# Second layer of a graph attention kernel: the exponential in pieces of 2048 columns in place of 1024

### What is the reference?

```python
def _L1_gnn_ref(node_matrix, adjacency_matrix, W, a):
    h = jnp.einsum('nf,kfp->knp', node_matrix, W)
    a_src = a[:, :FP, 0]
    a_dst = a[:, FP:, 0]
    f1 = jnp.einsum('knp,kp->kn', h, a_src)
    f2 = jnp.einsum('knp,kp->kn', h, a_dst)
    e = jax.nn.leaky_relu(f2[:, :, None] + f1[:, None, :], negative_slope=ALPHA)
    e = jnp.where(adjacency_matrix[None, :, :] > 0, e, NEG_INF)
    att = jax.nn.softmax(e, axis=-1)
    out = jnp.einsum('knm,kmp->knp', att, h)
    return jnp.transpose(out, (1, 0, 2)).reshape(N, K * FP)
# x = x + _L0_gnn_ref(relu(layernorm(x)), x2, v, adj)
# x = x + _L1_gnn_ref(relu(layernorm(x)), adj, W, a)
```

### Which lines change?

With `EK, EW = 2, HALF` a row tile's exponential is two instructions of 2048 columns, and the semaphore `exp` counts 4 for a unit, not 8. ScalarE issues one at each of `b` = 1, 5, 9 and 13, where it issued one of 1024 columns at every odd `b`. TensorE waits for them ahead of turns 0 and 8, where it waited ahead of turns 0, 4, 8 and 12.

```diff
-    EK, EW = 4, N // 4
+    EK, EW = 2, HALF
...
-                if b % 4 == 0:
-                    pe.wait_ge(s["exp"], u.at(8, 5 + b // 4))
+                if b % 8 == 0:
+                    pe.wait_ge(s["exp"], u.at(2 * EK, EK + 1 + b // 8))
...
-                dve.wait_ge(s["exp"], u.at(8, 0))
+                dve.wait_ge(s["exp"], u.at(2 * EK, 0))
...
-                n += 3 - 2 * layer
-                return (1 + n // 4, n % 4)
+                n += 1
+                return (1 + n // EK, n % EK)
...
-                    if b % 2 == layer:
-                        exp(u, *tile_chunk(b // 2))
+                    if b % 4 == 1:
+                        exp(u, *tile_chunk(b // 4))
```

### What did one profiled run look like?

How to read it: one execution, slowest core, us unless ns; L and a number is a source line. 1 busy time by engine, 2 the same in 40 slices (tenths; PEclk the granted TensorE clock), 3 DMA queues, 4 the chain that set the end, 5 groups by cost and what they waited for, 6 DMA issues and landing times. The chain is left out here.

```text
span 5031.1 us, 142643 instructions
## 1 busy us (share of the span) xinstructions
PE 4798.8 (95%) x46338; PEld 2761.8 (55%) x46338; DVE 4659.2 (93%) x6610; ACT 3717.4 (74%) x5769; POOL 1242.4 (25%) x5139
## 2 busy tenths in 40 slices
PE   3899999999999999999976999999999999999999
PEld 1444444444444444444433666666666666666666
DVE  4899999999999999999867999999999999999997
ACT  2555556666666666666534999999999999999998
POOL 0555555555555555555400000000000000000000
PEclk7999999999999999999988999999999999999999
DMA  9777765333533335333134212231214111141110
GB/s 249 174 170 164 165 137 101 70 75 71 108 71 72 74 71 108 70 76 67 43 125 153 76 56 75 84 123 56 75 56 150 57 74 57 73 134 74 58 71 27
DMA packets 328008, 476.95 MB, mean 95 GB/s; under 512 B 95968, under 2 KB 211168, under 8 KB 309520
## 3 DMA queue, kind: packets, MB, share of 16 engines
q1 hardware_dynamic: 311056, 467.89, 35.1%
q10 hardware_dynamic: 16896, 8.39, 0.6%
HBM read 408.62 MB, written 67.57 MB: 95 GB/s over the span
## 5 line engine op out<-in xcount | busy, mean ns | idle before, releaser
L1413 ACT ACTIVATE b_z<-b_z,b_nm 128x1024 f32<-128x1024 f32 x1024 | 1167.7, 1142 | 687.4 <-POOLq L1211 687.3
L1358 DVE CUSTOM_DVE_ANT_0 b_z<-b_s_ps,b_mask 128x1024 f32<-128x1024 f32 x1024 | 1206.4, 1214 | 108.9 <-PE b_s_ps L1234 99.4
L947 ACT ACTIVATE d_z<-d_z,d_nm 128x1024 f32<-128x1024 f32 x1024 | 1186.6, 1159 | 26.8 <-DVE d_nm L875 26.8
L1234 PE MATMUL b_s_ps<-b_k,b_q 64*32 64x512 f32 x16384 | 1044.7, 606 | 78.6 <-DVE b_mx L1358 64.5
L968 ACT ACTIVATE d_pt<-d_t_ps 128x1024 f32<-128x1024 f32 x1024 | 1051.5, 1027 | 42.1 <-PE d_t_ps L688 42.1
L688 PE MATMUL d_t_ps<-ident,d_z 128*128 128x128 f32 x8192 | 1016.2, 277 | 0.4 <-ACT d_pt L968 0.4
L724 PE MATMUL d_o_ps<-d_pt,d_v 128*64 128x256 f32 x8192 | 997.4, 385 | 0.0
L688 PEld LDWEIGHTS d_t_ps<-ident,d_z 128*128 128x128 f32 x8192 | 886.5, 141 | 166.7 <-ACT d_z L947 77.9
L1368 DVE STREAM_TRANSPOSE b_z<-b_z 128x768 f32<-128x768 f32 x1024 | 939.0, 956 | 1.7 <-ACT b_z L1413 1.7
L821 DVE SCALAR_TENSOR_TENSOR d_z<-d_f_low,f,d_f_bc 128x2048 f32<-128x2048 f32 (+1 forms) x256 | 737.0, 2879 | 3.7 <-DMA d_f_low<-f 3.7
L842 DVE CUSTOM_DVE_ANT_0 d_z<-d_z,d_mask 128x2048 f32<-128x2048 f32 (+1 forms) x256 | 721.7, 2819 | 0.2 <-DVE d_z L821 0.2
(11 more groups left out here) (89 smaller groups left out, 3258.8 us busy)
## 6 DMA issues: line engine op xcount, KB each, us to landing
d_mask<-masks SPq DMA_DIRECT2D x128, 1024.0 KB, 6.7
b_mask<-masks SPq DMA_DIRECT2D x384, 256.0 KB, 6.8
b_adj<-in_adj SPq DMA_DIRECT2D x128, 512.0 KB, 9.4
masks<-b_mask SPq DMA_DIRECT2D x128, 256.0 KB, 4.0
b_q<-queries SPq DMA_DIRECT2D x256, 64.0 KB, 2.6
d_f_bc<-f SPq DMA_DIRECT2D x8, 2048.0 KB, 7.1
d_f_low<-f SPq DMA_DIRECT2D x8, 1536.0 KB, 10.9
b_z<-in_x SPq DMA_DIRECT2D x4, 2048.0 KB, 16.5
```

The lines of the kernel that those rows point to most:

```text
L947: nc.scalar.activation(zc, zc, ACT.Exp, bias=nm[:, v8:v8 + 1], accum_out=rs[:, v8, e:e + 1]).then_inc(s["exp"], 1)
L1234: mm = pe.matmul(s_ps[32 * i:32 * i + 32, bank + j, :], q_sb[DH * j:DH * j + DH, h2, 32 * g:32 * g + 32], k_sb[DH * j:DH * j + DH, h2, i, ...
L1358: nc.vector.tensor_tensor_reduce(out=z[:, sl, g, :], in0=s_ps[:, bank:bank + 2, :].rearrange("p b n -> p (b n)"), in1=mask[:, slot, g, :], ...
L1413: nc.scalar.activation(z[:, sl, g, :], z[:, sl, g, :], ACT.Exp, bias=nm[:, sl, g:g + 1], accum_out=rs[:, sl, g:g + 1]).then_inc(s["exp"], 1)
```

### How fast was the old version?

| | before |
|---|---|
| median of 3 runs | 5031.56 us (5030.45 to 5031.97) |
| profiled execution | 5032.83 us, span 5031.1 us |
| TensorE busy | 4798.8 us, 95% of the span |
| VectorE busy | 4659.2 us, 93% |
| ScalarE busy | 3717.4 us, 74% |
| exponentials of the second layer | 1024 of 128x1024, mean 1159 ns |
| copies of turned blocks, second layer | 1024 of 128x1024, mean 1027 ns |

### What happened to the run time?

Change in run time: +3.7%.

The changed kernel took 5218.24 us (median of 4 runs, 5217.03 to 5219.45), the kernel before 5031.77 us beside it (4 runs, 5030.45 to 5032.28): a ratio of 1.0372, with a 95% interval of 1.0359 to 1.0385. That is 186.5 us slower, 1.457 us for each of the 128 units of the second layer.

The account below looks back on a forecast made before the run. The prediction took TensorE, busy all the time in the second layer, to set the pace. A stall of 1.3 us in each of 128 units, 166 us, added to 5031.6 us gave about 5195 us, range 5150 to 5235 us.

Parts of the forecast that it names:

- ScalarE's saving buys nothing: Second layer: longer exponentials free some 1.2 us of ScalarE per unit, none on TensorE's path, so no time is gained.
- The late maximum moves with TensorE: Next tile's row maximum, at 4007.96, follows masking of a part TensorE fills before turn 4, so it moves with TensorE.
- The stall: Products of blocks 4 and 5: their copy lands late behind the exponential at b = 5, stalling TensorE about 1.3 us per unit.
- No idle time to win it back from: Second layer: TensorE, busy all 500 us of a stretch, cannot recover the 1.3 us lost in every unit.
- the later copies in time: ScalarE's copies after that of blocks 4 and 5 still land in time with the 1.3 us shift.
- The way to no loss: VectorE's slack brings the maximum earlier, the copy lands in time: about 5028 us; chance within 0.2% 0.06, faster 0.04.

### Why was the prediction right, and where its size was off?

**The main cause.** The change moved ScalarE's exponentials to earlier places in its fixed order, ahead of copies they used to follow, and the one for the next row tile has to wait there for a row maximum that VectorE delivers late. ScalarE stood idle about 1.9 us in each unit for it, ran 2.00 us of exponential, and only then copied the turned blocks that TensorE wanted. A unit took TensorE 19.48 us where it had taken 18.04: 1.44 us in each of 128 units, 184 of the 186.5 us. With every exponential two steps later in the order, and nothing else of the change undone, the kernel took 5035.08 us where 5218.24 us had been measured. With the order changed and the width left at 1024 it took 5251.62 us. So the order costs, not the width.

**ScalarE's saving buys nothing: right.** The prediction priced the half row at 2.0 us against 2.3 for two pieces, and gave the difference no weight, since TensorE was busy all the time. Measured: 2005 ns, and 2.28 us from the start of a pair of pieces to the copy behind it. With the exponentials back behind their copies ScalarE was 50 us less busy per 1000 us (884 against 934), 0.9 us a unit where the forecast reckoned 1.2, and the time was that of before within 0.2%. The Trainium skill, page "ScalarE: Activation LUTs", section "What ACT_TABLE_LOAD costs", gives an activation with a per-partition bias as 280 ns + 0.833 ns per column. An estimate by that formula gives 1133 and 1986 ns; the trace agrees within 3%, with 1159 and 2005. Its page "Perfetto Trace Analysis", section "Optimizing Scalar/DVE Operations", says that larger operations can improve throughput if the engine is saturated. ScalarE was not the saturated engine here: from 3500 to 4500 us of the kernel before it was idle for 6.6% and TensorE not at all, and the larger operations, with their order put right, gained no time.

**The late maximum moves with TensorE: right.** The prediction said that VectorE's slack would not bring it forward, because the masking before it needs a part that TensorE fills just ahead of turn 4. That masking belongs to the tile behind; the maximum stands after it only by VectorE's fixed order. The maximum came 1.59 us after turn 4 began in both traces (4007.96 - 4006.37 before, 4015.58 - 4013.99 after), although VectorE was idle for 9.8% of the time from 4000 to 4500 us after and 3.2% before. Taking that maximum one step earlier in VectorE's order, ahead of that masking, cut ScalarE's wait from 1.92 to 0.21 us and removed this stall.

**The stall: right in kind, a little small.** The forecast had the late copy land 1.3 us after TensorE wants it, and added that to every unit; 1.44 us were measured. Three small terms make the difference, all counted from the start of turn 4 (the turning of blocks 4 to 7):

- The copy was forecast to land at 4.63 us, and the products of block 4 began at 4.67 (4018.66 - 4013.99). That step was right within 0.04 us.
- The forecast had TensorE want it at 3.34 us, in the middle of the 1.95 us that the sixteen products show as their duration. But that duration runs past the start of the next group, at 1.88 us. Taken one by one in the trace before, the ninth product starts at 4009.65, which is 3.28 us: 0.06 us earlier.
- The eight products behind the gap took 1.02 us to the next turns, where they had taken 0.97: 0.05 us that the forecast did not have.

So the products came 1.39 us late and the turns behind them 1.44 us. That TensorE's idle time in the trace is 1.30 us, just the size forecast, is chance: it is counted from the end of the matmuls ahead of the gap. The 0.15 us that was missing, times 128, is 19 us. The forecast's sum as written, 5031.6 + 166, gives 5198 us and not 5195, and the measured 5218 us is 20 us above it.

**No idle time to win it back from, and the later copies in time: right for this kernel.** The second held only because of the first stall. The exponential at `b` = 13 also stands ahead of a copy (blocks 12 and 13) and behind a late maximum. That maximum comes 9.6 us after the start of turn 4 in both kernels (4015.95 - 4006.37 before, 4023.56 - 4013.99 after). In the changed kernel the first stall lies between: it sets ScalarE and TensorE back, but not VectorE, so ScalarE's wait for this maximum was only 0.24 us and its copy was in time. With the first stall removed, by moving one exponential or by taking one maximum earlier, the kernel took 5175.69 and 5171.29 us, not 5031: 22 and 24% of the loss went, and the rest came out as stalls at blocks 8 to 13. The prediction did not tell of this second collision.

**The way to no loss did not come about.** It needed VectorE's slack to bring the maximum forward by itself. The maximum's place in VectorE's order, behind a masking that waits for TensorE's fill, forbids that; with its place moved ahead of that masking and nothing else, it did come forward, and the kernel still took 5171.29 us because of the second collision.

### What carries over to other kernels?

On an engine that works in order, a longer instruction at a different step is two changes; ask of each instruction moved ahead of another what it waits for, and who waits for the one it now stands in front of. ScalarE, busy for 93% but off the critical path, gave nothing back when it had less to do, but one wait in it ahead of the wrong copy stalled the engine that sets the time. When a stall repeats in every unit, look for the next one that it hides before pricing a repair: here two repairs of the first stall each won back only about a quarter.

### What did the runs show of the hardware?

A stall of TensorE cost more than its idle time in the trace. Sixteen products took 1.88 us from the first one's start to the next group in an unbroken row. With a gap of 1.30 us in their middle they took 3.40 us (the changed kernel), with one of 1.58 us 3.68 (order alone), with one of 0.67 us 2.77 (one exponential moved) and with one of 0.93 us 3.04 (maximum taken earlier): each time some 0.22 us more than the gap. About 0.17 us of it is the end of the matmuls ahead of the gap (1.08 us from the start of eight, where the ninth starts after 0.91 in the unbroken row), and 0.05 us lies behind the gap. The ends of matmuls in the profile are modelled, so a stall is better priced from start to start.

A stall of up to 1.6 us in every unit of 19 to 20 us left TensorE's clock alone: the granted clock stayed 1.00, its level of 2.4 GHz, with TensorE busy 934 of 1000 us (3500 to 4500) in the changed kernel and 920 in the one with the changed order and the old width. The Trainium skill, page "TensorE: Matmul & The Clock Gate", section "Part 1: The HAM clock gate (the "warmup" mystery)", says that this clock is gated by how busy the engine has been. The trace of the kernel before bears it out at another place: between the layers, from 2650 to 2750 us, TensorE was busy 62 of 100 us, and the granted clock was 0.81 on average in the first half and 0.75 in the second, so part of it ran at the lower level of 1.2 GHz.
